# Silu in place of tanh and a product in the last batch's feed-forward of a transformer layer

## The edit

For the last batch alone, ScalarE computes silu of the scaled gate product directly, and VectorE does the one multiplication by up. The scale of the last output loses its factor 0.5 / 127. A one-element silu stands before the last LayerNorm's copies on ScalarE, so that the table set with silu is loaded there. The earlier batches keep tanh and the two VectorE instructions. All waits and semaphore counts between the engines stay, but that within the gating.

```diff
+        silu_table = sb("silu_table", [1, 1])
...
+                def silu(m):
+                    act.wait_ge(gu_mm, count(MT, B - 1, m))
+                    act.activation(gated_tile(B - 1, m), ps[:, gu_bank(B - 1, m), 0:T], ACT.Silu, scale=W_SCALE
                                    ).then_inc(tanh_done, 1)
...
                 run(step)
+                act.activation(silu_table[:], minus_half[0:1, 0:1], ACT.Silu)
                 last_norm_hi()
-                tanh(B - 1, 0)
+                silu(0)
                 for m in range(MT):
                     if m + 1 < MT:
-                        tanh(B - 1, m + 1)
+                        silu(m + 1)
                     gated_hi(B - 1, m)
...
-                                                 0.5 * W_SCALE ** 3, row, ALU.mult, ALU.add
+                                                 W_SCALE ** 2, row, ALU.mult, ALU.add
...
+                def last_gating(m):
+                    dve.wait_ge(tanh_done, count(MT, B - 1, m))
+                    th = gated_tile(B - 1, m)
+                    dve.tensor_tensor(th, th, ps[:, gu_bank(B - 1, m), T:2 * T], ALU.mult
+                                      ).then_inc(gated_done, 1)
...
                 for m in range(MT):
-                    gating(B - 1, m)
+                    last_gating(m)
                 last_gated_lo()
                 last_output()
```

More of the change, by code:

```diff
@@ L967, in tanh @@
                                    ).then_inc(tanh_done, 1)
+                def silu(m):
+                    act.wait_ge(gu_mm, count(MT, B - 1, m))
+                    act.activation(gated_tile(B - 1, m), ps[:, gu_bank(B - 1, m), 0:T], ACT.Silu, scale=W_SCALE
+                                   ).then_inc(tanh_done, 1)
                 def gated_hi(batch, m):
```

## What the kernel has to compute

```python
h = gelu(x[:, 1:] @ W1 + x[:, :1] @ W2 + b)            # 255 tokens of 256 features
h = h + attention(layernorm(h))                         # 16 heads of 64, T5 relative bias
# feed-forward, 768 hidden, integer weights times 1/127:
gate = einsum('bsd,hd->bsh', layernorm(h), w_gate / 127)
up   = einsum('bsd,hd->bsh', layernorm(h), w_up / 127)
h = h + einsum('bsh,dh->bsd', jax.nn.silu(gate) * up, w_down / 127)
```

## Where the time went without the edit

| | |
|---|---|
| time, median of 3 runs | 268.47 us (267.55 to 270.39) |
| the profiled execution's own time | 268.23 us |
| its span on the slowest core | 266.1 us |
| TensorE matmul busy | 243.4 us (91%) |
| VectorE busy | 211.4 us (79%) |
| ScalarE busy | 181.1 us (68%) |
| GpSimd busy | 152.0 us (57%) |
| granted clock of TensorE, 251.7 to 262.2 us | 1.00 |

### Profiler output for the unedited kernel

The page is one execution under the profiler, slowest core; times in us unless marked ns, Lnnn a source line. Parts: engine busy times, 40 slices in busy tenths (PEclk is TensorE's granted clock), DMA queues, the critical chain, the costliest instruction groups (busy, mean ns, idle before and its releaser), DMA issues.

```text
span 266.1 us, 6187 instructions; the slowest of 8 cores (262.8 to 266.1 us)
## 1 busy us (share of the span) xinstructions
PE 243.4 (91%) x2262; PEld 222.3 (84%) x2262; DVE 211.4 (79%) x640; ACT 181.1 (68%) x501; POOL 152.0 (57%) x194
## 2 busy tenths in 40 slices
PE   8795897997879979999999999999999999889894
PEld 5494776997768868999999998999999999779793
DVE  0351669889889999988977999989778999877773
ACT  2145577797868877778877577888775778784251
POOL 4110114898768556985754569857446677473231
PEclk9797598999999999999999999999999999999999
DMA  4969999400000000000000100000001000000011
GB/s 126 332 134 185 260 252 284 143 3 0 2 1 1 2 1 2 0 2 4 0 2 0 41 2 4 0 2 0 2 0 43 2 2 2 0 1 2 0 42 44
DMA packets 8938, 12.85 MB, mean 48 GB/s; under 512 B 925, under 2 KB 6346, under 8 KB 8906
## 3 DMA queue, kind: packets, MB, share of 16 engines
q1 hardware_dynamic: 8474, 12.30, 17.4%
q10 hardware_dynamic: 432, 0.12, 0.2%
HBM read 11.34 MB, written 1.08 MB: 47 GB/s over the span
## 4 chain that ended last, share of the span: by engine, by line
PE 58%; DVE 21%; ACT 8%; issue 7%; DMA 2%; POOL 1%; ACTq 1%; DVEq 0%
PE ps L494 36%; PE ps L587 7%; PE ps L616 7%; DVE prob L1213 5%; ACT prob L936 4%; PE ps L604 4%; DVE pT L1221 3%; DMA hot_sb<-one_hot 2%; DVE qk L1189 2%; PE ps L519 2%; DVE heads L1249 2%; ACT qk L922 1%; DVE v L1197 1%; DVE stats L1116 1%; PE ps L543 1%
## 5 line engine op out<-in xcount | busy, mean ns | idle before, releaser
L424 POOL TENSOR_TENSOR prob<-prob,inv 128x510 f32<-128x510 f32 x63 | 64.3, 1037 | 60.7 <-DVE inv L1227 60.6
L936 ACT ACTIVATE prob<-prob,neg_top 128x255 f32<-128x255 f32 x128 | 63.5, 501 | 9.8 <-DVE neg_top L1213 9.7
L943 ACT ACTIVATE pT<-ps 128x512 fp32r<-128x512 f32 x64 | 34.8, 597 | 32.4 <-PE ps L604 32.4
L494 PE MATMUL ps<-xnT,wqk_hi 128*128 128x256 f32 x256 | 49.9, 293 | 3.1 <-DVE wqk_lo L1100 2.7
L1213 DVE CUSTOM_DVE_ANT_0 prob<-ps,bias 128x255 f32<-128x255 f32 x128 | 47.2, 419 | 4.8 <-PE ps L587 3.8
L616 PE MATMUL ps<-pT,v 128*128 128x256 f32 x248 | 38.0, 290 | 9.1 <-DVE pT L1221 8.6
L494 PEld LDWEIGHTS ps<-xnT,wqk_hi 128*128 128x128 f32 x256 | 41.0, 196 | 5.5 <-issue 3.0
L616 PEld LDWEIGHTS ps<-pT,v 128*128 128x128 f32 x248 | 32.6, 189 | 12.2 <-DVE pT L1221 10.5
L1221 DVE TENSOR_TENSOR pT<-ps,pT 128x512 fp32r<-128x512 f32 x64 | 41.6, 683 | 0.1
L494 PE MATMUL ps<-xnT,wqk_lo 128*128 128x256 f32 x128 | 36.7, 286 | 0.0
L587 PE MATMUL ps<-qk 64*128 64x256 f32 x384 | 32.7, 305 | 1.5 <-DVE qk L1189 1.5
(11 more groups left out here) (137 smaller groups left out, 478.1 us busy)
## 6 DMA issues: line engine op xcount, KB each, us to landing
bias<-bias_rows SPq DMA_DIRECT2D x8, 384.0 KB, 15.3
wqk_raw<-w_qk SPq DMA_DIRECT2D x4, 512.0 KB, 8.7
xt<-x_cols SPq DMA_DIRECT2D x4, 256.0 KB, 7.0
wv_raw<-w_v SPq DMA_DIRECT2D x2, 512.0 KB, 11.7
wo_raw<-w_o SPq DMA_DIRECT2D x1, 1024.0 KB, 16.3
wg_raw<-w_gate SPq DMA_DIRECT2D x1, 768.0 KB, 14.9
wu_raw<-w_up SPq DMA_DIRECT2D x1, 768.0 KB, 15.8
wd_raw<-w_down SPq DMA_DIRECT2D x1, 768.0 KB, 19.4
```

The lines of the kernel that those rows point to most:

```text
L424: pool.tensor_tensor(pr, pr, by, ALU.mult).then_inc(prob_done, 1)
L494: mm = pe.matmul(dst, lhs(a, k), rhs(b, k), start=(start and n == 0), stop=(stop and n == last), skip_group_check=skip)
L936: ex = act.activation(pr, pr, ACT.Exp, bias=neg_top[:, g % 2, hh, t:t + 1], scale=-1.0, accum_out=total[:, g % 2, hh, t:t + 1])
L943: act.activation(transposed(0, half), transposed_in(half), ACT.Copy).then_inc(pT_hi, 1)
```

## A guess before measuring

The prediction took TensorE to bound the last feed-forward, followed by one VectorE addition and the store. With gain 0 and cost 0 on the path, 268.47 + 0 - 0 gave 268.4 us, range 267.5 to 269.4 us.

## Measured

Change in run time: -0.36%.

The changed kernel takes 267.95 us (267.12 to 269.22, 22 runs), the kernel before 268.75 us (267.08 to 270.39, 22 runs). The ratio is 0.9964, 95% interval [0.9946, 0.9982]: 0.5 to 1.5 us faster, small but clear of the scatter. The forecast was 268.4 us and no change.

What follows compares the result with a forecast made beforehand.

Steps and rivals of the forecast that it cites:

- its zero: Whole kernel: gain on the path 0 and cost on the path 0, so no change, 268.4 us.
- TensorE sets the pace of the last feed-forward: Last batch's feed-forward: the chain of waits follows TensorE without a gap for 8.55 us from 253.56 us.
- the 2.5 us taken from VectorE: Six last-batch gatings: one VectorE instruction of 0.42 us less in each, 2.5 us in all, none in the chain.
- The table load is hidden: ScalarE ahead of the LayerNorm copies: load 1.28 us, dummy silu some 0.2, within 3.42 us idle; path cost 0.
- The slack of 0.64 us: Last chain of the feed-forward: its 0.64 us of slack would still hold a silu 0.2 us longer than tanh.
- Five of the six copies into the high half start where they did: ScalarE, last batch: the next activation runs first and waits for TensorE, so only the last copy moves.
- The operands are there before TensorE comes to them: Last down products: every operand is ready before TensorE needs it, narrowly, so the path gains 0.
- The 24 products in 3.07 us: Last down products on TensorE: 3.07 us, no more than 0.12 us each and a first one of 0.28.
- The last low half comes earlier: End of the last gating: low half moves from 261.12 to about 260.7 us; the 0.46 us shortens a hidden wait.
- The sum: Whole kernel: 268.47 + 0 - 0, forecast as 268.4 us, with one VectorE addition and the store after TensorE.
- The range and the chance of no change above 1%: Whole kernel: 267.5 to 269.4 us; within 1% 0.93, faster by over 1% 0.03, slower by over 1% 0.04.

Runs made afterwards that it cites:

- the copy of the kernel before: The kernel before, unchanged, measured once more as if it were another kernel: 269.19 us, ratio to before 1.0018 [0.9983, 1.0054].

## Afterwards

### Why the prediction was right in its size and wrong in its zero

The change brings 0.36% (interval 0.18 to 0.54%), and the main cause is outside the arithmetic: the last low half is ready 0.35 us earlier against the last additions, with it TensorE leaves its last wait and jumps out of its branch 0.35 us earlier, and the 16 KB instruction fetch of that jump lies over SyncE's last store issue for less time or ends before it would hold it. From the last additions to the end the cores took 3.87 us before and 3.41 us after; with the jump taken out of the unchanged kernel, gating as slow as ever, they took 3.23 us, and with the second VectorE instruction put back into the last gating alone, 3.94 us. In the kernel without the jump that issue took 0.43 us on all eight cores.

- **TensorE sets the pace of the last feed-forward, and the 2.5 us taken from VectorE are off the path.** Right but for 0.06 us of stall and for the last gating, both below. TensorE is busy for 5.80 of 5.80 us in the gate and up products in both traces. With five of the six instructions put back the time from the last LayerNorm's first statistics to the last additions was 13.57 us, and 13.53 with none.
- **The table load is hidden.** Right. It takes 1.28 us, begins as soon as the last earlier copy into a high half is done, and leaves 1.89 us of idle time. The Trainium skill, "ScalarE: Activation LUTs", What ACT_TABLE_LOAD costs, has about 1283 ns for it, and the trace agrees with 1283 ns. Where the same section of the Trainium skill adds a drain of about 1380 ns to each switch, the trace differs: the load starts 0.02 us behind the copy (249.18 and 249.16 us), and the one-element silu 0.01 us behind the load. Silu takes 384 ns on a tile where tanh took 385. The slack of 0.64 us that was named in case silu were slower is 0.51 us in the trace after, from the end of the last low half at 261.90 us to the weight load at 262.41 that waits for it.
- **Five of the six copies into the high half start where they did.** This step failed, by 0.09 us. It took the activation ahead of the copy as the copy's only bound; the gating of m = 0 ended at 255.84 us and the copy followed at 255.87, 0.37 us behind the start of tanh. Now it follows 0.28 us behind the start of silu (256.31 to 256.59). So the low halves of these five come 0.09 us sooner behind the activations.
- **The operands are there before TensorE comes to them, "narrowly", so the path gains 0.** This failed too, at the fifth block of the down products. The 24 products in 3.07 us hid a stall: in the trace the starts lie 0.12 us apart but for one gap of 0.20 us at m = 4, whose first weight load starts at 261.00 us, behind the low half that is done at 260.95. After the change there is no such gap, 0.08 us less, and the piece takes 3.00 us. All in all the stretch from the last LayerNorm's first statistics to the last additions went from 13.64 to 13.53 us; with the first five gatings long, and the gap back, it took 13.57. The rest of the difference is in the 48 gate and up products, which took 5.72 us in all traces with tanh and 5.66 in 31 of 32 with silu, also where all six gatings were long; it isn't from the gatings.
- **The last low half comes earlier and that shortens a wait that is hidden already.** That it comes earlier is right: counted from the last LayerNorm's first statistics it is done 0.47 us sooner, for 0.46 forecast, and 0.35 us sooner against the last additions, which themselves move. That nothing hangs on it is the step that cost most, 0.46 us of 0.57. The forecast followed the waits of the matrix products and stopped at the last of them. Behind that wait the sequencer of TensorE has no more waits: it hands on its last products and jumps, while the products still run. The sum took the last addition and the store as a fixed tail. They are not: the issue of SyncE's last store took 0.86 to 1.26 us before and 0.45 to 0.89 after.
- **The range and the chance of no change above 1%.** Right: 267.95 us lies in 267.5 to 269.4, and 0.36% is within 1%. But the range was made for the scatter of the runs around a zero, and the interval of the ratio does not hold 1: a real gain fell inside it by luck, not by the mechanism.

What is shown of the measured 0.97 us (268.75 times 0.0036) is 0.57 us in the profiles of the two kernels, and 0.51 us in those of a second run of both (13.63 - 13.51 and 3.80 - 3.41); from the 32nd of the attention's 128 exponentials to the end, with the start left out, the whole difference is 0.58 us. In the mean span of all cores with one granted clock (0.973 or 0.974) it is 0.61 us in runs side by side, but the changed kernel itself came out at 264.41 and at 264.16 us there. The rest is within the scatter of 8-core runs: the unchanged kernel measured against itself came out at 1.0018 [0.9983, 1.0054].

Open is this: with silu, its load and the second VectorE instruction back in all six gatings, the span at equal clock is 0.42 us under that of before. From the 32nd exponential on, the same kernel is only 0.16 us under it (182.85 against 183.01): 0.05 in the products, 0.04 in the store, and 0.07 us ahead of the last LayerNorm, a stretch that takes 165.49 to 165.51 us in all kernels with silu and 165.55 to 165.60 in those with tanh. The other 0.26 us lies ahead of that exponential, in code that no edit touches, or is scatter, as between the two measurements of the changed kernel. TensorE starts its gate and up products 118.7 ns apart in 31 of 32 traces of kernels with silu and 120.0 ns apart in those with tanh; in the down products it is 118.4 ns in the same 31, and 117.4 to 118.7 ns with tanh. Whether that comes from silu, from the new tile, which may move others in the memory, or from something else wasn't tried.

### What to carry to other kernels

A wait that holds up no product any more can still be the last one of the engine's sequencer: look at what that sequencer does next. If it is a jump out of a branch at the kernel's end, its instruction fetch falls into the last stores; bring the last operand earlier, or do away with the jump, which gave the most in the store here (3.87 to 3.23 us, where the change gave 3.87 to 3.41). Where forecast slack is of the size of what is to be judged (0.08 us of stall here), read starts one by one, not the sum of a merged row. And a gain of 0.2% on 8 cores is better read from stretches of all cores behind the scattered start than from medians: the same kernel against itself gave medians 0.96 us apart and spans at equal clock up to 0.25 us apart, but 0.12 us or less from the 32nd exponential on.

### What the runs showed of the hardware

- The jump at the end of TensorE's branch is on the sequencer for 3.27 to 3.85 us on the 56 cores of the seven profiles that have it, while the same line's first branch, which falls through, is 88 ns. The Trainium skill, "Advanced Engine Details and Errata", Control Flow Timing, has about 108 ns for a compare-and-branch: the branch that falls through is near that, and the jump out of the block, which comes with a fetch, is not. The Trainium skill, "Advanced Engine Details and Errata", ISA Cache, has lines of 16 KB for 256 instructions; the trace agrees with its 16 KB per instruction packet.
- An instruction fetch of one engine delays the store issue of another. In the seven profiles with the jump the last issue ended 0.34 to 0.40 us behind the fetch whenever that ended later than 1.0 us after the additions' start; without a fetch it took 427 to 430 ns on all eight cores.
- The same is seen at the earlier stores, where no run took the fetch away. After the first 70 us SyncE issues 704 stores in the eight profiles. Every one of the 130 issues of over 0.55 us had a 16 KB instruction fetch under it and ended 0.17 to 0.47 us behind it. That is also so in the kernel without the branch, where an issue of an earlier store took up to 2.24 us. Of the 574 shorter issues 141 met a fetch too, so a fetch does not hold every issue.
- The fetch takes 0.9 to 1.4 us for 16 KB, and its length differs from core to core in one execution. That is most of the scatter of the store stretch, 3.60 to 4.10 us in the copy of the kernel before and 3.18 to 3.27 us without the fetch.
